# Token-major attention output, values ahead of the second scores, the output projection one turn later, and quantised weights loaded after the setup

### What does this kernel compute?

```python
# x: (32, 64, 256), ctx: (32, 1601, 64), 16 heads of 16 features
qp = layernorm(x) @ Wq.T
k, v = split(ctx @ Wkv_expand.T, 2)                  # 256 features each
scores = einsum('bhqd,bhkd->bhqk', heads(qp), heads(k)) / sqrt(16)
scores = where(tril, scores, finfo.min)
attn = softmax(scores, axis=-1)
out = einsum('bhqk,bhkd->bhqd', attn, heads(v))      # per head
x = x + merge_heads(out) @ Wout.T
# then: x = x + bitlinear block (ternary weights w_gate, w_down), x = x + MoE block
```

### Which lines change?

Scores: `kbd` now holds four copies per group of 64 features instead of eight per 128; the two halves of the PE rows (r) take four heads each, into psS[0] and psS[1]. A score matmul has 64 rows, 64 columns and 256 moving columns, and there are eight for a token tile, where there were four of 128 rows and 512 moving columns. The copies are made by POOL from one copy of the keys that ACT writes (`k_sb`).

Softmax and values: the exponentials are not normalised any more. `vbd` is kept zeroed, with two columns of ones, so that the product gives the sums too; ACT writes the values into it, without a mask. The product is now token-major: the probabilities are the weights, the values (34 columns) move. DVE takes the reciprocal of the sums and multiplies the output (`normed`, 128x256), PE transposes it (`out_transposed`) and ACT and DVE split it. The projection comes a turn later (`four`, i - 3), so there are eleven turns, and all are written out without a loop. `values(i - 1, 0)` stands ahead of the second scores.

Context: both halves of the partitions get the transposed context, the upper half becomes the low part, so keys and values take two matmuls of 128 rows each where they took three of 64.

Other moves: POOL normalises the tokens, and rounds all the weights in turns 2 to 5; the setup loads x first and Wkv twice; the loads of the second block's weights are issued at the start of the attention block.

```diff
@@ setup_stage
+                sp.dma_start(k.x[:, 0:2, :], x_v[:, 0:2, :]).then_inc(k.x_loaded[0], 16)
                 sp.dma_start(wq[:, :, :], Wq.rearrange("(c p) i -> p c i", p=P)).then_inc(w_loaded[0], 16)
                 sp.dma_start(wo[:, :, :], Wout.rearrange("(c p) i -> p c i", p=P)).then_inc(w_loaded[1], 16)
-                sp.dma_start(wkv[:, :, :], Wkv.rearrange("(c p) i -> p c i", p=P)).then_inc(w_loaded[2], 16)
-                sp.dma_start(k.x[:, 0:2, :], x_v[:, 0:2, :]).then_inc(k.x_loaded[0], 16)
+                for dup in range(2):
+                    sp.dma_start(wkv[:, :, dup, :], Wkv.rearrange("(c p) i -> p c i", p=P)).then_inc(w_loaded[2], 16)
                 sp.dma_start(k.x[:, 2:NT, :], x_v[:, 2:NT, :]).then_inc(k.x_loaded[1], 16)
-                w_gate, w_down, g_gate, g_down = k.bit_weights
-                sp.dma_start(k.wg_nat[:, :, :], w_gate.rearrange("(c p) i -> p c i", p=P)).then_inc(k.bit_loaded, 16)
...
+                nc.vector.memset(k.wkvT_lo[L:2 * L, :].bitcast(F32), 0.0)
+                nc.vector.memset(k.vbd[:, :, :, :, :], 0.0).then_inc(vbd_zeroed, 1)
...
@@ attention_stage
+            @block.sync
+            def _(sp):
+                w_gate, w_down, g_gate, g_down = k.bit_weights
+                sp.dma_start(k.wg_nat[:, :, :], w_gate.rearrange("(c p) i -> p c i", p=P)).then_inc(k.bit_loaded, 16)
...
+                def normed(j, t):
+                    need(dve, s_at, 4 * j + 2 * t + 2)
+                    need(dve, s_norm, 2 * j + t)
+                    nc.vector.reciprocal(rinv[:, :, :], psO[:, :, 2 * HD:2 * HD + 2]).then_inc(s_rinv, 1)
+                    need(dve, s_rinv, 2 * j + t + 1)
+                    need(dve, s_oT, j)
+                    nc.vector.tensor_tensor(
+                        o[:, t, :].rearrange("p (g a d) -> p g a d", g=NH // 2, a=2),
+                        psO[:, :, 0:2 * HD].rearrange("p g (a d) -> p g a d", a=2),
+                        rinv[:, :, :].unsqueeze(3).to_broadcast([P, NH // 2, 2, HD]), ALU.mult).then_inc(s_norm, 1)
...
+                    if four:
+                        residual(i - 3)
                     if one:
+                        low_h(i)
+                        low_c(i)
...
                     if two:
                         shifted(i - 1, 0)
+                    if three:
+                        normed(i - 2, 0)
+                    if two:
                         shifted(i - 1, 1)
-                        sums(i - 1, 0)
+                    if three:
+                        normed(i - 2, 1)
                     if two:
                         shifted(i - 1, 2)
...
                     if three:
                         out_low(i - 2)
                     if two:
+                        shifted(i - 1, 3)
...
+                def normalised(i):
+                    need(pool, s_hT, i)
+                    for t in range(2):
+                        n = 2 * i + t
+                        nc.gpsimd.tensor_scalar(h[:, t, :], k.x[:, n, :], k.row_less[:, n:n + 1],
+                                                k.row_rstd[:, n:n + 1], ALU.add, ALU.mult).then_inc(s_h, 1)
+                def keys(i):
+                    need(pool, s_ksb, i + 1)
+                    need(pool, s_score, 2 * (i - 1))
+                    for hh in range(HPR):
+                        nc.gpsimd.tensor_scalar(kbd[:, i % 2, :, hh, :], k_sb[:, :, :], k.headmask[:, hh:hh + 1], 1.0,
+                                                ALU.mult, ALU.mult).then_inc(s_kbd, 1)
...
+                    if three:
+                        probs_out(i - 2, 0)
+                        probs_out(i - 2, 1)
+                    if one:
+                        high_parts(i)
+                    if i == 1:
+                        weight_sums(0)
                     if two:
                         exps(i - 1, 0)
                     if three:
+                        probs_out(i - 2, 2)
+                        probs_out(i - 2, 3)
                     if two:
                         exps(i - 1, 1)
                     if one:
-                        queries(i, par)
-                        keys(i, par, 0, 3)
+                        queries(i)
+                        keys(i)
                     if two:
+                        values(i - 1, 0)
                     if three:
                         out_high(i - 2)
                     if two:
+                        values(i - 1, 1)
+                        exps(i - 1, 2)
                         exps(i - 1, 3)
...
+                    for r in range(2):
+                        nc.tensor.matmul(psS[r][:, :], k.identb[:, :],
+                                         k.causal[:, :, :].rearrange("p h s -> p (h s)"), start=True, stop=True,
+                                         skip_group_check=True)
+                    for m in range(DC):
+                        for bb in range(2):
+                            for r in range(2):
+                                tok = slice(t * P + bb * S, t * P + (bb + 1) * S)
+                                rows = slice(r * 64, (r + 1) * 64)
+                                out = psS[r][bb * S:(bb + 1) * S, m * HPR * S:(m + 1) * HPR * S]
+                                last = nc.tensor.matmul(out.rearrange("p (h s) -> p h s", h=HPR),
+                                                        q_sb[rows, j % 2, m, tok], kbd[rows, j % 2, m, :, tok],
+                                                        start=False, stop=True, skip_group_check=True)
...
+                            last = nc.tensor.matmul(psO[bb * S:(bb + 1) * S, pair, :],
+                                                    pT[:, u % 2, hp, bb * S:(bb + 1) * S],
+                                                    k.vbd[:, j % 2, 2 * t + bb, pair, :], start=True, stop=True)
```

More of the change, by code:

```diff
@@ L368, in weight_means @@
                                                 ALU.max).then_inc(s_wmean, 1)
-                    dve.wait_ge(s_wmean, 2)
+                    need(dve, s_wmean, 2)
                     nc.vector.reciprocal(wrec[:, :], k.wmean[:, :]).then_inc(s_wrec, 1)
-                def turn(i, par, one, two, three):
-                    if not two and not one:
-                        for n in range(2):
-                            ternary(nc.vector, dve, s_tern3, 3, n)
-                    more = one and not (isinstance(i, int) and i == NP - 1)
+                for i in range(NP + 3):
+                    one, two, three, four = i < NP, 0 < i <= NP, 1 < i <= NP + 1, i > 2
+                    if four:
+                        residual(i - 3)
@@ L385, in turn @@
                     if two:
                         shifted(i - 1, 2)
-                        sums(i - 1, 1)
-                        values(i - 1, 1 - par, 0)
-                        shifted(i - 1, 3)
-                        values(i - 1, 1 - par, 1)
                     if three:
                         out_low(i - 2)
-                    if more:
-                        if one and not three:
-                            dve.wait_ge(k.row_rstd_ready, 3 if two else 2)
-                        normalised(i + 1)
@@ L397, in turn @@
-                    if one and not two:
-                        row_statistics(nc, k, dve, 2)
                     if two:
-                        sums(i - 1, 2)
-                        sums(i - 1, 3)
-                    if two and not three and one:
+                        shifted(i - 1, 3)
+                    if i == 1:
                         weight_means()
-                    if three:
-                        residual(i - 2)
-                normalised(0)
-                all_turns(dve, turn)
@@ L430, in _ @@
-                TERNARY_TURNS = (1, NP - 2, NP - 1)
-                def turn(i, par, one, two, three):
-                    if one and not (isinstance(i, int) and i == NP - 1):
-                        context(i + 1)
-                    if two:
-                        quotient(i - 1, 0, 1 - par)
-                    if one and not two:
-                        row_inv_std(nc, k, pool, 1)
-                        row_inv_std(nc, k, pool, 2)
-                    if two:
-                        for u in range(1, 4):
-                            quotient(i - 1, u, 1 - par)
-                    if isinstance(i, int) and i in TERNARY_TURNS:
-                        for n in range(2):
-                            ternary(nc.gpsimd, pool, s_tern, TERNARY_TURNS.index(i), n)
+                    need(pool, s_cT, i)
@@ L614, in probs_transposed, with values @@
[L614 to L617 removed]
+                def values(j, half):
+                    if half == 0 and j + 1 < NP:
+                        need(pe, s_cTlo, j + 2)
+                    if half == 1:
+                        need(pe, s_vbd, 2 * j + 1)
+                    for bb in range(2):
+                        c = cst[:, j % 2, 2 * half + bb, :, :].rearrange("p a s -> p (a s)")
```

(33 more changed lines are left out.)

454 lines of the change are left out of this document (193 added, 261 removed).

### What does the profiler show before the change?

One profiled execution on the slowest core, in us unless ns is written; L12 is line 12 of the kernel. 1 busy time (PEld: TensorE's weight loads), 2 busy tenths in 40 slices (PEclk: granted clock), 3 DMA queues, 4 the chain that ended last, 5 costly groups with the idle time before them and its releaser, 6 DMA issues.

```text
span 717.5 us, 10700 instructions
## 1 busy us (share of the span) xinstructions
PE 608.1 (85%) x3504; PEld 457.9 (64%) x3524; DVE 450.6 (63%) x862; ACT 326.6 (46%) x528; POOL 149.7 (21%) x180
## 2 busy tenths in 40 slices
PE   1678988886376665785899999999999999999996
PEld 1346556655123333673688888888888888888884
DVE  2567787877899997597345545545555555555553
ACT  2656666663579995473332323323332323323322
POOL 2252222452766774520000000000000000000000
PEclk9989999999669996597899999999999999999999
DMA  9300000000100000674322121321223121231211
GB/s 268 127 1 1 1 0 0 2 1 2 59 0 2 1 0 1 208 223 112 96 69 64 66 67 59 121 70 60 67 65 117 66 65 58 72 118 58 68 64 45
DMA packets 36822, 45.73 MB, mean 64 GB/s; under 512 B 10112, under 2 KB 24080, under 8 KB 36656
## 3 DMA queue, kind: packets, MB, share of 16 engines
q1 hardware_dynamic: 33696, 41.06, 18.5%
q0 software_dynamic: 1008, 3.67, 1.5%
q10 hardware_dynamic: 2080, 0.52, 0.4%
HBM read 40.91 MB, written 4.33 MB: 63 GB/s over the span
## 4 chain that ended last, share of the span: by engine, by line
PE 51%; DVE 0%; ACT 0%; issue 0%; DVEq 0%
PE psG L1448 6%; PE psU L1449 6%; PE psU L1448 6%; PE psU L1450 6%; PE psG L1449 6%; PE psY L1461 6%; PE psG L1450 6%; PE psY L1464 6%; PE psY L1463 6%; PE psT L1474 1%; DVE x_tok L1552 0%; ACT x_tok L1516 0%; DVE act_lo L1545 0%; DVE x_tok L1543 0%; DVE x_tok L1539 0%; ACT act_hi L1510 0%
## 5 line engine op out<-in xcount | busy, mean ns | idle before, releaser
L1510 ACT ACTIVATE act_hi<-x_tok 128x512 fp32r<-128x512 f32 x88 | 55.6, 632 | 197.8 <-DVE x_tok L1543 197.8
L1539 DVE TENSOR_TENSOR x_tok<-psU,x_tok 128x512 f32<-128x512 f32 x88 | 60.8, 691 | 109.0 <-PE psU L1450 109.0
L1545 DVE TENSOR_TENSOR act_lo<-x_tok,act_hi 128x512 fp32r<-128x512 f32 x88 | 61.0, 693 | 63.8 <-ACT act_hi L1510 63.8
L1504 ACT ACTIVATE x_tok<-psG 128x512 f32<-128x512 f32 x88 | 52.6, 598 | 47.6 <-PE psG L1450 46.9
L1448 PE MATMUL psG<-h3T_hi,wg_lo 128*128 (+1 forms) x176 | 69.4, 394 | 2.2 <-PEq L1149 2.2
L1461 PE MATMUL psY<-act_hi,wd_lo 128*128 128x512 f32 x176 | 68.9, 392 | 1.6 <-DVE act_lo L1545 1.6
L1448 PE MATMUL psU<-h3T_hi,wu_lo 128*128 (+1 forms) x176 | 69.0, 392 | 0.0
L1449 PE MATMUL psU<-h3T_lo,wu_hi 128*128 (+1 forms) x176 | 69.0, 392 | 0.0
L1450 PE MATMUL psU<-h3T_hi,wu_hi 128*128 (+1 forms) x176 | 69.0, 392 | 0.0
L1449 PE MATMUL psG<-h3T_lo,wg_hi 128*128 (+1 forms) x176 | 68.7, 390 | 0.0
L1450 PE MATMUL psG<-h3T_hi,wg_hi 128*128 (+1 forms) x176 | 68.6, 390 | 0.0
(11 more groups left out here) (226 smaller groups left out, 1233.7 us busy)
## 6 DMA issues: line engine op xcount, KB each, us to landing
cw_rows<-cw_spill SPq DMA_DIRECT2D x80, 128.0 KB, 2.9
cw_rows<-cw_spill SPq DMA_DIRECT2D x16, 224.0 KB, 2.9
cw_rows<-cw_spill SPq DMA_DIRECT2D x16, 192.0 KB, 2.6
w_stage<-in_L_ffn_w_gate_dram SPq DMA_DIRECT2D x11, 256.0 KB, 3.4
w_stage<-in_L_ffn_w_up_dram SPq DMA_DIRECT2D x11, 256.0 KB, 3.4
cw_rows<-cw_spill SPq DMA_DIRECT2D x16, 160.0 KB, 2.6
wg_nat<-in_L_attn_w_gate_dram SPq DMA_DIRECT2D x1, 2048.0 KB, 16.5
x_spill<-x_tok SPq DMA_DIRECT2D x1, 2048.0 KB, 7.7
```

Source lines behind the costliest of these rows:

```text
L1504: nc.scalar.activation(a[s % 2][:, :], psG[s % 2][:, :], ACT.Silu).then_inc(s_silu, 1)
L1510: nc.scalar.activation(a_hi[s % 2][:, :], a[s % 2][:, :], ACT.Copy).then_inc(s_hi, 1)
L1539: nc.vector.tensor_tensor(a[s % 2][:, :], psU[s % 2][:, :], a[s % 2][:, :], ALU.mult).then_inc(s_t, 1)
L1545: nc.vector.tensor_tensor(a_lo[s % 2][:, :], a[s % 2][:, :], a_hi[s % 2][:, :].bitcast(F32), ALU.subtract).then_inc(s_lo, 1)
```

### How fast was the old version?

| what | value |
|---|---|
| median of 3 runs | 717.98 us (716.79 to 719.18) |
| profiled execution, own time | 719.02 us |
| span from the first to the last instruction of it | 717.50 us |
| PE busy | 608.1 us (85% of the span) |
| DVE busy | 450.6 us (63%) |
| ACT busy | 326.6 us (46%) |
| POOL busy | 149.7 us (21%) |
| mean granted TensorE clock | 0.943 of full speed |

### What happened to the run time?

Change in run time: -4.6%.

The changed kernel takes 685.31 us (median of 4 runs, 684.45 to 685.62) against 718.11 us for the kernel before (4 runs beside it, 716.79 to 719.18): a ratio of 0.954, 95% interval 0.952 to 0.956. The profiled execution took 684.45 us, its span is 682.9; before, 719.02 and 717.5. By the profiled executions, from which the prediction reckoned, it is faster by 34.6 us where 28.9 were forecast (32.8 by the medians). 690 was forecast; the range of 681 to 706 held.

What follows compares the result with a forecast made beforehand. The loop from projection to projection was to bind at 13.4 us, not PE's 12.2. Start -2.5, turns 0 and 1 -3.8, turns 2 to 7 -22.9, tail +0.3 gave -28.9 from 719.02: 690 us, range 681 to 706.

Steps and rivals of the forecast that it cites:

- The steady turn: Turns 2 to 7 of attention: 13.5 us each, PE's work 12.2; with low-clock stretches 83.5 instead of 106.4, -22.9.
- the loop: Round trip over PE, ACT and DVE from one projection's start to the next: 13.4 us, binding instead of PE's 12.2.
- Scores: PE's score groups in attention: sixteen matmuls on four array quarters side by side, 0.86 + 0.15 us; with masks 3.0 per turn.
- The rule against it: Products with the values: a 25 ns floor per matmul means 34 columns save nothing; by columns alone 0.7 less per turn.
- The start: Setup to attention's first matmul: 15.2 us instead of 17.65, -2.5, bounds 0 and -3.9.
- Turns 0 and 1: First two attention turns: turn 2 starts near 42 instead of 48.31, -3.8 without the start's 2.5; bounds -1 and -6.
- Tail: Attention's last turns, now three instead of two: 22.6 us instead of 22.33, +0.3.
- After attention: Code behind attention, from 177.03 us in the kernel before: the same code, 0 change.
- A: Rival, scores: only the column halves of the array overlap; 14.8 us per turn, 700 us in all; chance 0.14.
- B: Rival, scores: the 64x64 matmuls run one after another, groups grow from 1.5 to 4.1; 725 us, slower; chance 0.05.
- C: Rival, steady turns: queues and handovers bind harder than the loop; 15.5 us per turn, 704 us; chance 0.16.
- D: Rival, every turn: POOL, twice as slow beside DVE, holds the scores, so the gain is not there; chance 0.03.

Runs made afterwards that it cites:

- the doubled copies: Changed kernel with POOL making each of the four key copies twice, first into a spare buffer: 688.22 us, ratio 0.961 to the kernel before.
- the last run: Changed kernel with second weight sum ahead of turn 2's first exponential, means' PE products ahead of second scores, DVE's part ahead of third `shifted`: 678.69 us.

### Why was the prediction right, step by step?

**The steady turn.** 13.5 was forecast and 13.54 measured, but not as composed. The prediction had PE at 12.2 and the loop at 13.4, so the loop was to bind. PE's work is 13.0. Slot by slot, scores with their masks 3.11 (3.0 taken), projection 1.54, keys 0.58, values 1.04 and the transposes are as forecast within some 0.1; the products with the values take 1.06 for two where 0.76 was taken, 0.6 more per turn, by their weight columns (33 ns a record, 20 with half of them). The loop does bind: PE waits 0.52 for it in each turn, and with those products made shorter the turn stops at 13.34. But its 13.5 are in part luck, since two errors in it cancel. From the projection to the second products it takes 7.6 us (79.23 to 86.86) where 8.1 were taken, and from there to the next projection 5.9 (to 92.76) where 5.3 were taken, mainly because the products take 1.08 in this place and not 0.38. Of the 2.5 us that the prediction added to turns 2 to 7 for the low clock, 0.6 came: 81.76 from 39.64 to 121.40, less six turns of 13.53.

**Scores.** Taken as 1.01 a group with four quarters at work, measured 1.03; without the overlap of the row halves 1.92.

**The rule against it.** 34 columns were to save nothing if a floor per matmul binds. The rows agree that the columns saved nothing: 18 cost as much as 34. The floor is not the cause, since the same count of instructions with 32 weight columns takes 20 ns a record. By the Trainium skill (TensorE: Matmul & The Clock Gate, Back-to-back issue gap) about 25 ns would have been the least from start to start; the 20 ns lie below it, and they are a mean over records on two halves of the columns. The prediction should have weighed the weight load. By the Trainium skill (TensorE: Matmul & The Clock Gate, LDWEIGHTS (loading the stationary operand)) a load takes its columns divided by 1.2, in ns, so 53 for 64 columns and 27 for 32. The trace agrees with the difference: 137 and 111 ns, 26 less. An estimate from that page's rule for two column halves side by side is 13 ns less per record, and 33 less 20 is 13; that the loads of the halves run side by side is not shown.

**The start** was 1.1 short. The step that failed took over the 2.15 us between SP's last issue and the first matmul of before; after, POOL's copy and the first `h` take 1.03. The later Wkv was sized within 0.5: `wkvT_lo` ends at 12.76, 12.3 was forecast.

**Turns 0 and 1** were 3.0 short at the border of the table, beyond the bound of -6; by the transposes of h they were 1.3 short and inside it. The first scores came as forecast (24.06 for 24.9), the first sum too (25.87 to 29.5). The failed step is "exponentials, queries' and keys' copies and values to 33.2, second scores to 35.2": PE's second scores wait for DVE's `sub` alone, not for ACT, and came at 30.17, done by 31.3. ACT was the next limit: exponentials to 34.94, then the second sum that PE waits for. The last run shows that this wait could be taken off as well.

**Tail** 0.4 longer than forecast: the last projection still waits 1.41 us for `oT_lo`, since no turn follows to cover it, and the matmuls behind it ran at 0.21 each instead of 0.12, at a granted clock of 0.91 over the tail. **After attention** 2.0 us were gained that the prediction did not have. The same code took 535.7 to 541.2 us over the twelve profiled executions of the changed kernel and its variants, 540.2 before, so nothing follows from it about the change.

**Rivals.** A and B fall with the 1.03 and 1.92 us. C, 15.5 per turn by handovers, falls with 13.54; the queues do bind, but at 13.5. D falls with the doubled copies: POOL's keys are ready at 92.1, the scores want them at 94.9. The late projection and the values' place, for which the prediction gave no price of their own, are worth 0.46 and 0.28 us a turn; moving the loads is worth 4.5 to 5 us in the profile and 4.3 by the medians, of which the rest of the new setup gives back about 0.9 (first matmul at 18.52 with the loads in the setup, 17.65 before).

### What carries over to other kernels?

Price a small product by what it loads as well as by what it moves: here about half as many moving columns and twice as many weight columns made a record longer, 33 ns instead of 24. When two limits are within half a microsecond (here PE's 13.0 and the loop's 13.5), taking time off one shows up as a wait in the other, so look at both before shortening either. And at a stage's beginning, follow each queue's own conditions one by one: a matmul that stands behind others in the listing need not wait for what they wait for, and a small side job (a weight sum, a mean) placed at the end of a turn can hold the fullest engine for 4 us.

### What was not expected of the hardware?

Where PE had waited 2.41 us for the weight means, its next matmuls ran at 0.21 us for 256 columns, where those of a steady turn take 0.12: over the twelve of the projection that is 1 us on top of the wait. It is the lower of the two levels of TensorE's clock, 1.2 instead of 2.4 GHz, for most of 3.74 us. That the one wait brought it about is not shown: in the last run the clock was low from 44.50 with no wait over 1.09 us in the ten us before.

The four loads of 3.8 MB hold the queue that issues them for 12.5 us (4.63 to 17.10) when they are issued right behind the setup's other loads, and for 3.8 us (13.02 to 16.77) when they are issued 8.6 us after those, with x still landing until about 15.5. And a record of the products with the values took 33 ns with 34 moving columns and with 18 alike, and 20 with half of the weight columns.
